# Row products of layers 0 to 2 as plain f32 matmuls, and d rows from transposes

## What was changed

The copies of the layer-0 and layer-2 sums, and of the turned layer-1 input, out of PSUM are now one ScalarE copy in f32 (`evacuate`); the VectorE subtraction (`evacuate_lo`) is gone, and so is the split of the weights. A row product is one f32 matmul in place of three f32r ones. The d rows, formerly products of a broadcast weight column with the split input, are transposes of a broadcast column of `h1s`, the layer-1 rows as copied to SBUF. The turned layer-1 input has its own buffer `h1t` and no longer shares `u` with layer 2. The order of the steps on all engines, and of the side banks, is made anew; of that only a part is shown.

```diff
@@ ScalarE @@
-            def evacuate_hi(b, step, h, dst, done):
-                if step == "hT" and exists(b - 3):
-
-                    wait(act, *filled("L2p1", b - 3))
-                    wait(act, moments_done, b - 2)
+            def evacuate(b, step, h, dst):
                 k, n = side(f"{step}{h}", b)
                 act.wait_ge(side_full[k], n + 1)
                 nc.scalar.activation(dst[:, h * HALF:(h + 1) * HALF], side_bank[k][:, :],
-                                     ACT.Copy).then_inc(done, 1)
+                                     ACT.Copy).then_inc(side_free[k], 1)
...
             def stage_h1(b, k):
                 wait(act, h1_lo_done, b)
                 wait(act, s_ready, b)
+                if exists(b - 1):
+                    wait(act, *filled("D1", b - 1))
@@ VectorE @@
-            def evacuate_lo(b, step, h, hi, lo, hi_done):
-
-                k, n = side(f"{step}{h}", b)
-                dve.wait_ge(hi_done, 2 * b + h + 1)
-                cols = slice(h * HALF, (h + 1) * HALF)
-                nc.vector.tensor_tensor(lo[:, cols], side_bank[k][:, :], hi[:, cols].bitcast(f32),
-                                        ALU.subtract).then_inc(side_free[k], 1)
...
             def split_u2(b):
                 wait(dve, h_ready[2], b + 1)
-                user = min(b + 2, B - 1) if known(b) else b + 2
-                wait(dve, *filled("D1", user))
-                wait(dve, *filled("h1_2", user))
+                wait(dve, moments_done, b)
+                if exists(b - 1):
+                    wait(dve, *filled("L2p1", b - 1))
@@ TensorE @@
-            def rows_out(b, step, prop, h, r_hi, r_lo):
+            def rows_out(b, step, prop, h, ot, w):
 
                 wait(pe, *drained(f"{prop}{h}", b))
                 bank, full = take(f"{step}{h}", b)
                 for q in range(HT):
-                    block_ = slice((h * HT + q) * P, (h * HT + q + 1) * P)
-                    last = product(bank[:, q * P:(q + 1) * P], ot_hi[:, block_], ot_lo[:, block_], r_hi[:, :], r_lo[:, :])
+                    last = nc.tensor.matmul(bank[:, q * P:(q + 1) * P], ot[:, (h * HT + q) * P:(h * HT + q + 1) * P],
+                                            w[:, :], start=True, stop=True)
...
                 for q, i in enumerate(H1_TILES[k]):
-                    last = product(bank[:, q * (C + 2):(q + 1) * (C + 2)], u_hi[:, i * P:(i + 1) * P],
-                                   u_lo[:, i * P:(i + 1) * P], w1_hi[:, :], w1_lo[:, :])
+                    last = nc.tensor.matmul(bank[:, q * (C + 2):(q + 1) * (C + 2)], h1t[:, i * P:(i + 1) * P],
+                                            w1a[:, :], start=True, stop=True)
...
             def l1_rows(b, h):
 
-                wait(pe, *drained(f"hT{h}", b))
-                cols = slice(h * HALF, (h + 1) * HALF)
+                wait(pe, *drained(f"h1_{h + 1}", b))
                 bank, full = take(f"D{h}", b)
-                product(bank[:, :], w1_hi[:, C + 1:C + 2].broadcast_to([P, P]),
-                        w1_lo[:, C + 1:C + 2].broadcast_to([P, P]),
-                        u_hi[:, cols], u_lo[:, cols]).then_inc(full, 1)
+                for q in range(HT):
+                    i = h * HT + q
+                    last = turn(bank[:, q * P:(q + 1) * P], h1s[:, i, C + 1:C + 2].broadcast_to([P, P]))
+                last.then_inc(full, 1)
...
             def iteration(t):
-                turn_p(t - 1, 2)
-                rows_out(t + 1, "L0w", "L0p", 1, w0t_hi, w0t_lo)
-                l1_project(t, 0)
+                l1_project(t, 1)
                 turn_p(t - 1, 3)
-                l1_project(t, 1)
+                rows_out(t + 1, "L0w", "L0p", 1, ot0, w0t)
+                attend(t - 1, 0)
                 l1_rows(t, 0)
-                attend(t - 1, 0)
-                l1_rows(t, 1)
                 l1_project(t, 2)
                 turn_p(t - 1, 4)
                 turn_p(t - 1, 5)
+                l1_rows(t, 1)
                 attend(t - 1, 1)
```

More of the change, by code:

```diff
@@ L34 @@
 STAGES = 3
[L37 to L45, removed]
+FILL_STEPS = [("L0p0", 0), ("L0p1", 0), ("L0w0", 0), ("L0w1", 0), ("L0p0", 1), ("hT0", 0), ("L0p1", 1), ("L0w0", 1),
+              ("hT1", 0), ("h1_0", 0)]
+SIDE_STEPS = [("h1_1", 0), ("L0w1", 1), ("D0", 0), ("h1_2", 0), ("D1", 0), ("L2p0", -2), ("L2p1", -2), ("L2w0", -2),
+              ("L2w1", -2), ("hT0", 1), ("hT1", 1), ("BT0", -1), ("L0p0", 2), ("BT1", -1), ("L0p1", 2), ("L0w0", 2),
+              ("h1_0", 1)]
+DRAIN_STEPS = [("h1_1", 7), ("D0", 7), ("h1_2", 7), ("D1", 7), ("L2p0", 5), ("L2w0", 5), ("L2p1", 5), ("L2w1", 5),
+               ("BT0", 6), ("BT1", 6), ("L2p0", 6), ("L2p1", 6), ("L2w0", 6), ("L2w1", 6), ("BT0", 7), ("BT1", 7),
+               ("L2p0", 7), ("L2w0", 7), ("L2p1", 7), ("L2w1", 7)]
 SIDE_BANK = {"BT0": 1, "BT1": 0, "D0": 1, "D1": 0, "L0p0": 0, "L0p1": 1, "L0w0": 0, "L0w1": 1, "L2p0": 1, "L2p1": 0,
-             "L2w0": 1, "L2w1": 0, "h1_0": 0, "h1_1": 0, "h1_2": 1, "hT0": 0, "hT1": 1}
+             "L2w0": 1, "L2w1": 0, "h1_0": 1, "h1_1": 0, "h1_2": 0, "hT0": 0, "hT1": 1}
 H1_TILES = (range(0, 3), range(3, 6), range(6, 8))
@@ L190, in build @@
         d2_row = sb("d2_row", [P, N])
-        prod = sb("prod", [P, N])
+        h1t = sb("h1t", [P, N])
         tm = sb("tm", [P, 4, N])
[L193 to L196, removed]
+        w0t = sb("w0t", [P, C])
+        w1a = sb("w1a", [P, C + 2])
         ident_r = sb("ident_r", [P, P], f32r)
@@ L283, in drained @@
             return side_free[k], n + 1
+        W_STEPS = 14
         LN_STEPS = [11, 10, 10]
@@ L526, in fill @@
                 coefficients(1, 1)
[L527 to L530, removed]
             def iteration(t):
-                bias_xb(t - 1)
[L534 to L540, removed]
+                g_low(t + 2)
+                bias_xc(t + 2)
+                h1_low(t)
+                coefficients(t - 1, 2)
+                u2_low(t - 1)
+                coefficients(t + 2, 1)
+                coefficients(t + 3, 0)
+                bias_xb(t - 1)
             def drain():
+                h1_low(B - 1)
+                coefficients(B - 2, 2)
+                u2_low(B - 2)
+                bias_xb(B - 2)
                 coefficients3(0)
-                bias_xb(B - 2)
                 coefficients3(1)
@@ L714, in fill @@
                 apply_norm(0, 0)
+                evacuate(0, "L0p", 0, ot0)
                 apply_norm(1, 0)
-                evacuate_hi(0, "L0p", 0, ot_hi, o0_hi)
-                evacuate_hi(0, "L0p", 1, ot_hi, o0_hi)
+                evacuate(0, "L0p", 1, ot0)
                 apply_norm(0, 1)
[L719 to L722, removed]
+                evacuate(1, "L0p", 0, ot0)
+                evacuate(0, "hT", 0, h1t)
+                evacuate(1, "L0p", 1, ot0)
+                evacuate(0, "hT", 1, h1t)
                 stage_h1(0, 0)
+                stage_h1(0, 1)
+                stage_h1(0, 2)
+                spread_d(0, 0)
+                spread_d(0, 1)
             def iteration(t):
[L726 to L733, removed]
+                exponential(t - 1, 7)
+                apply_norm(t + 1, 1)
+                read_moments(t - 2)
                 pt_high(t - 1, 5)
-                exponential(t - 1, 7)
-                read_moments(t - 2)
+                evacuate(t - 2, "L2p", 0, ot2)
                 evacuate_av(t - 1, 0)
-                apply_norm(t + 1, 1)
-                evacuate_hi(t - 2, "L2p", 0, ot_hi, o2_hi)
                 spread_hw(t - 2)
                 exponential(t, 0)
-                evacuate_hi(t - 2, "L2p", 1, ot_hi, o2_hi)
+                evacuate(t - 2, "L2p", 1, ot2)
                 pt_high(t - 1, 6)
@@ L753, in iteration @@
                 evacuate_av(t - 1, 1)
+                evacuate(t + 2, "L0p", 0, ot0)
+                split_h1(t)
                 exponential(t, 4)
-                evacuate_hi(t + 2, "L0p", 0, ot_hi, o0_hi)
-                split_h1(t)
                 exponential(t, 5)
-                evacuate_hi(t + 2, "L0p", 1, ot_hi, o0_hi)
+                evacuate(t + 2, "L0p", 1, ot0)
+                pt_high(t, 2)
                 stage_h1(t + 1, 0)
-                pt_high(t, 2)
-            def drain():
[L764 to L771, removed]
+                stage_h1(t + 1, 1)
+                pt_high(t, 3)
+                apply_norm(t - 1, 2)
+                spread_d(t + 1, 0)
+                stage_h1(t + 1, 2)
+                exponential(t, 6)
+                spread_d(t + 1, 1)
+                pt_high(t, 4)
+            def drain():
                 pt_high(B - 2, 5)
@@ L797, in drain @@
                 pt_high(B - 1, 5)
+                evacuate_av(B - 1, 0)
+                pt_high(B - 1, 6)
+                spread_hw(B - 2)
+                evacuate(B - 2, "L2p", 0, ot2)
                 exponential(B - 1, 7)
-                spread_hw(B - 2)
-                evacuate_hi(B - 2, "L2p", 0, ot_hi, o2_hi)
-                pt_high(B - 1, 6)
```

(167 more changed lines are left out.)

151 lines of the change are left out of this document (56 added, 95 removed).

## What the kernel has to compute

```python
# h = relu(layernorm(x)) before each layer
# layer 0: A_hat = adj + I; d = rowsum(A_hat)**-0.5
x = x + einsum('nm,bmc->bnc', d[:, None] * A_hat * d[None, :], h) @ W.T + b
# layer 1: masked attention
h1 = h @ w
e = leaky_relu((h1 @ a_src)[:, :, None] + (h1 @ a_dst)[:, None, :], 0.2)
x = x + softmax(where(adj > 0, e, -inf), -1) @ h1
# layer 2
res = (h @ w_i)[:, :, None] + (h @ w_j)[:, None, :] + adj * w_r + g_b
x = x + einsum('bij,bjd->bid', res, h) @ weight + bias
# layer 3: x_all = h, adj h, adj^2 h, adj^3 h, and the last three once more
x = x + einsum('bnik,iok->bno', x_all, weight_1)
```

## The kernel as it stood

| | before |
|---|---|
| Median of 3 runs | 861.13 us (858.05 to 861.57) |
| Profiled execution, its own time | 862.26 us |
| Span of the profiled execution | 860.4 us |
| TensorE busy | 797.1 us (93%) |
| VectorE busy | 551.5 us (64%) |
| ScalarE busy | 387.0 us (45%) |
| GpSimd busy | 225.4 us (26%) |
| 425 to 485 us: TensorE, VectorE busy, granted clock | 47.77 us, 54.43 us, 0.86 |
| 605 to 860 us (layer 3): TensorE, VectorE busy, granted clock | 252.00 us, 74.12 us, 1.00 |

### One profiled run, no edit

The page is one execution under the profiler, slowest core; times in us unless marked ns, Lnnn a source line. Parts: engine busy times, 40 slices in busy tenths (PEclk is TensorE's granted clock), DMA queues, the critical chain, the costliest instruction groups (busy, mean ns, idle before and its releaser), DMA issues.

```text
span 860.4 us, 13013 instructions
## 1 busy us (share of the span) xinstructions
PE 797.1 (93%) x4513; PEld 690.3 (80%) x4513; DVE 551.5 (64%) x1435; ACT 387.0 (45%) x794; POOL 225.4 (26%) x385
## 2 busy tenths in 40 slices
PE   4597888999999999999889698999999999999998
PEld 4486788988988889988888686788888888888886
DVE  4534888898998999989989986742233543222211
ACT  5433667565755675647662657521121542111100
POOL 2441223634343435353151354200101110000000
PEclk7597699999999999999989799999999999999999
DMA  7010020100111011000100121030000001000011
GB/s 264 8 50 26 1 74 1 50 26 24 49 49 31 18 49 50 27 25 26 50 1 27 45 99 50 1 108 15 1 1 12 25 26 37 1 1 0 1 50 49
DMA packets 24020, 31.09 MB, mean 36 GB/s; under 512 B 1312, under 2 KB 18720, under 8 KB 23968
## 3 DMA queue, kind: packets, MB, share of 16 engines
q1 hardware_dynamic: 23968, 30.41, 10.2%
HBM read 17.83 MB, written 12.58 MB: 35 GB/s over the span
## 4 chain that ended last, share of the span: by engine, by line
PE 74%; DVE 9%; issue 8%; POOL 5%; ACT 2%; DMA 1%; SPq 1%; DVEq 0%; POOLq 0%; ACTq 0%
PE tr L1583 30%; PE side L1402 7%; PE side L1409 7%; PE side L1411 7%; PE pv_bank L1495 4%; PE tr L1373 3%; DVE tm L997 2%; PE side L1424 2%; PE side L1426 2%; PE side L1425 2%; POOL g_lo L474 2%; DVE xb L1092 2%; PE tr L1424 1%; PE tr L1426 1%; PE tr L1425 1%
## 5 line engine op out<-in xcount | busy, mean ns | idle before, releaser
L1583 PE MATMUL tr<-uu_hi,at_lo 128*128 128x512 f32 x384 | 149.9, 390 | 0.0
L1583 PE MATMUL tr<-uu_lo,at_hi 128*128 128x512 f32 x384 | 149.5, 389 | 0.0
L1583 PE MATMUL tr<-uu_hi,at_hi 128*128 128x512 f32 x384 | 149.4, 389 | 0.0
L709 ACT ACTIVATE uu_hi<-v 128x512 fp32r<-128x512 f32 x32 | 20.2, 632 | 153.2 <-DVE v L1153 153.2
L1153 DVE TENSOR_TENSOR v<-tr,v 128x512 f32<-128x512 f32 x32 | 22.1, 692 | 104.2 <-PE tr L1583 104.2
L1006 DVE CUSTOM_DVE_ANT_0 tm<-mask,tm 128x1024 f32<-128x1024 bf16 x64 | 86.5, 1367 | 0.5
L1373 PE MATMUL tr<-ident,tm 128*128 128x128 f32 x512 | 72.3, 291 | 15.1 <-DVE pt_lo L1014 8.9
L645 ACT ACTIVATE tm<-tm,dm 128x1024 f32<-128x1024 f32 x64 | 73.5, 1149 | 25.0 <-DVE dm L1006 23.2
L1583 PEld LDWEIGHTS tr<-uu_lo,at_hi 128*128 128x128 f32 x384 | 72.1, 188 | 14.9
L1583 PEld LDWEIGHTS tr<-uu_hi,at_lo 128*128 128x128 f32 x384 | 72.1, 188 | 14.9
L1583 PEld LDWEIGHTS tr<-uu_hi,at_hi 128*128 128x128 f32 x384 | 72.1, 188 | 14.9
(11 more groups left out here) (173 smaller groups left out, 1872.2 us busy)
## 6 DMA issues: line engine op xcount, KB each, us to landing
a_nat<-in_adj SPq DMA_DIRECT2D x8, 512.0 KB, 8.2
x_scratch<-xa SPq DMA_DIRECT2D x8, 512.0 KB, 4.6
xb<-x_scratch SPq DMA_DIRECT2D x8, 512.0 KB, 3.3
x_scratch<-xb SPq DMA_DIRECT2D x8, 512.0 KB, 2.6
xg<-x_scratch SPq DMA_DIRECT2D x8, 512.0 KB, 5.7
out<-xg SPq DMA_DIRECT2D x16, 256.0 KB, 2.3
xc<-in_x SPq DMA_DIRECT2D x7, 512.0 KB, 3.9
tm<-in_x SPq DMA_DIRECT2D x1, 512.0 KB, 9.4
```

Source lines behind the costliest of these rows:

```text
L1583: last = nc.tensor.matmul(ring[n % 4][:, :], w[:, j, i * P:(i + 1) * P], m[:, j, :], start=(j == 0 and w is at_lo), stop=(j == T - 1 and m ...
```

## Timing with the edit

Faster: a run takes 1.2% less time than it did.

The changed kernel takes 849.89 us (median of 4 runs, 848.42 to 850.24) against 860.16 us for the kernel before in the same comparison: ratio 0.9879, 95% interval 0.9853 to 0.9905. That is 10 us gained where 24 were forecast. The profiled execution took 850.24 us, with a span of 848.4 us.

A forecast was written before the change was run, and what follows sets the result against it. The prediction took TensorE to bound the repeated iterations. Savings of 2.6 us on products and 0.6 us on d rows made 3.2 us a batch, up to 26 us over eight; less new waits, 24 us, giving 837 us, range 826 to 850.

The forecast's parts named there:

- the direction: Whole kernel: the change makes it faster, chance 0.88; within half a per cent 0.07, slower 0.05.
- the likeliest engine: Repeated iterations: TensorE bounds them, busy 59.11 of 60 us, with VectorE at 56.57.
- the sum: TensorE work per batch: 2.6 us less from 24 products and 0.6 us less from the d rows, together 3.2 us.
- a little was taken off: Whole kernel: a small deduction for new waits, from up to 26 us for eight batches to 24 us.
- The products' cost: Row products on TensorE: 0.22 us plain against 0.32 split, a saving counted as 0.11 each, 24 a batch, 2.6 us.
- TensorE bounds the iteration, so TensorE time taken out shortens it: Iterations of about 55.2 us: removing 3.2 us of TensorE time a batch shortens them if VectorE shrinks and no new wait appears.
- Fill and drain should give about as much: Fill and drain, where TensorE waits: shorter chains and less VectorE work give about the full iterations' saving, 3.2 us a batch.
- the longer way to the d rows: Strongest opposing case: d rows wait for copied layer-1 rows, stalling VectorE, then TensorE; at 4 us a batch, 868 us.

## Afterwards

### Why the prediction was wrong

It had the direction and the likeliest engine, 837 us with a range of 826 to 850; the kernel took 849.89 us, inside the range by 0.1 us, which is luck. The gain was 10 us of 24. The step that failed is the value of the sum outside the full iterations: 12.8 us were summed for fill and drain, before a little was taken off, and 2 came.

**The cause of the measured gain.** It lies in the four full iterations, which take 54.1 us and not 56.5, 9.8 us of the 12.0 by which the profiled span fell. There it is the work taken off TensorE and off VectorE, each only in part, together with the new order of the steps. With TensorE's removed work put back alone the kernel took 859.04 us, and an iteration rose by 1.8 us. With VectorE's alone it took 858.80 us; of that an iteration has only 1.0 us, and the drain, where the change itself had gained nothing, 4.4 us. The order's part shows when the d rows are plain f32 matmuls in both: with the old order an iteration took 55.4 us, with the new one 54.3, and the transposes then gave 0.2 more.

**The products' cost: right, a little large.** The forecast took 0.22 us for a plain 128-column product from the two products of the moments' spread, against 0.32 for the split one, and four plain products measured 0.89 us. Half of the d rows as transposes took 0.44 us, against 0.41 from the transposes of the probabilities. But 0.32 less 0.22 us is a saving of 0.10, and I had counted 0.11 for each of the 24 products; with the d rows at 0.44 a half a batch saves 2.9 us of TensorE's time and not 3.2. Its busy time in an iteration fell by 2.8 us.

**"TensorE bounds the iteration, so TensorE time taken out shortens it": right in the main, sized too high.** TensorE was busy 59.11 of 60 us, and VectorE 56.57. I took the larger number as the limit and the other as slack of 3 us. TensorE is indeed busy for all but 0.9 us of an iteration before and 1.3 us after. But the engines' ordered lists wait on each other, and with less work on one, waits for the others grow: of 3.3 us of TensorE work put back into an iteration 1.8 came through, of 4.1 us of VectorE work 1.0. A full iteration fell by 2.4 us and not by 3.2, about 3 us less over four of them. VectorE didn't become idle either: it was busy 55.08 of 60 us afterwards.

**"Fill and drain should give about as much": wrong, the step that failed.** I counted 3.2 us for each of eight batches, but only four iterations are full. Fill and drain gave 2.1 and -0.3 us, about 11 us less than was counted for four batches (12.8 us). In the fill TensorE's busy time up to 185 us fell from 148.7 us (37.38 + 56.55 + 54.76) to 139.7, but a single wait of 9.6 us for the layer-1 norm of batch 1 appeared, where TensorE had waited 4.8 us before. In the drain 143.7 us stayed 143.9, though TensorE was busy 4.1 us less. With TensorE's work put back the drain took 142.3 us, at a granted clock of 0.95 and not 0.93, and with VectorE's 4.4 us more: TensorE's time alone doesn't set the drain.

**The order and the d rows: a cost that I had put into one sentence.** The forecast named the longer way to the d rows as the danger, with 868 us. It was real: with the new operations in the old order the kernel took 872.26 us, and TensorE waited 23.7 us for the copied layer-1 rows. The new order hides that wait (1.8 us left in all). It isn't free: with the plain products and single copies alone, in the old order and with the d rows as f32 matmuls that wait for no copy, the kernel took 846.35 us. There fill and drain gained 7.4 and 3.3 us (a fill counted from its first layer-0 matmul; 2.8 us by that count in the changed kernel), so that the hope for them was nearly right for the products, though part of it may be TensorE's granted clock, 0.92 and 0.94 against 0.88 and 0.90. The new order with those same d rows took 847.90 us, with 2.7 us more in the fill and 2.7 more in the drain and 1.1 us less in each iteration. The transposes then added 1.9 and 0.9 us to fill and drain for 0.2 us an iteration. The change as a whole thus shows no advantage over its first part alone; whether it is worse stays open, since the intervals of these ratios overlap (0.9838, 0.9856 and 0.9879 of the time before).

What stays open is which entry of the new lists makes fill and drain longer. For the fill the traces give two candidates, on the way to the ScalarE step for which TensorE waited 9.6 us. The changed kernel:

```profile
74.58 1.65 DVE L914 BATCH_NORM_STATS2 st<-xa 128x6 f32<-128x128 f32 x8
76.95 0.21 POOL L290 TENSOR_TENSOR lt<-st 128x8 f32<-128x8 f32 x1 [0.26 <-issue]
82.36 0.96 POOL L312 TENSOR_TENSOR nb<-lt,rstd 128x8 f32<-128x8 f32 x1
83.35 3.19 ACT L592 ACTIVATE xa<-xa,nb,rstd 128x128 f32<-128x128 f32 x8 [5.20 <-POOL nb L312]
```

The old order with d by f32 matmuls:

```profile
71.74 1.65 DVE L919 BATCH_NORM_STATS2 st<-xa 128x6 f32<-128x128 f32 x8
73.89 0.21 POOL L290 TENSOR_TENSOR lt<-st 128x8 f32<-128x8 f32 x1 [10.35 <-issue]
77.25 0.20 POOL L312 TENSOR_TENSOR nb<-lt,rstd 128x8 f32<-128x8 f32 x1
77.99 3.18 ACT L593 ACTIVATE xa<-xa,nb,rstd 128x128 f32<-128x128 f32 x8
```

First, TensorE's new list has two of the three layer-1 product steps of batch 0 ahead of the second half of batch 1's row product, and VectorE's statistics of batch 1 start 2.8 us later (1.9 us, counted from the first layer-0 matmul). Second, GpSimd then takes 6.4 us for the coefficients (76.95 to 83.32 us) and not 3.6, while VectorE's scores run. ScalarE's norm stands ahead of the first exponential in both lists; in the old order it does not wait, in the changed kernel 5.2 us. Moving one entry alone was not tried, and what lengthens the drain was not looked for.

### What to carry to other kernels

- Where two engines are both over 90% busy and work through ordered lists, price the removal on each by a fraction of its work, not by all of it on the busier one; here a microsecond of TensorE put back cost about 0.55 us of an iteration and one of VectorE 0.25. The fractions hold for one order of the lists: in the old order 2.3 us less of TensorE's busy time and the same six VectorE subtractions gone gave only 1.2 us.
- Count a saving only over the stages in which it can act: in the fill here a shorter step became a longer wait (4.8 us before, 9.6 us after), and the granted clock of fill and drain, 0.87 to 0.95, differed from kernel to kernel.
- A change that comes with a new order of the lists is two changes. Ask what the operations do in the old order, and test the dependency that forced the new one apart from the rest.

### What the runs showed of the hardware

A plain f32 matmul is cheaper than three f32r ones at 128 columns (0.22 against 0.32 us) but not at 512. The two instructions of one plain product of 512 columns, in the kernel with the d rows as f32 matmuls, took 0.85 us from start to the next work, where a split product of three took 3 x 0.23 us, 0.69:

```profile
113.16 1.02 PE L1427 MATMUL side<-h1t,w1a 128*128 128x512 f32 x2
114.01 1.26 PE L1328 MATMUL tr<-ident,tm 128*128 128x128 f32 x10
```

The Trainium skill, page "FP8 and Floating Point Precision", section "TensorE Precision Notes", says that true FP32 takes four passes through the array. At 512 columns the trace about agrees (0.85 us is 3.7 times the 0.23 us of one f32r matmul); at 128 columns it does not: 0.22 us is two times the 0.11 us of one f32r matmul.

Where tiles lie in SBUF matters to TensorE. With a new tile of 144 bytes a partition ahead of the others the 512-column matmuls of layer 3 started 0.234 us apart, with one of 256 bytes 0.227, and the part behind the last moments product took 324.1 against 315.3 us. The two kernels differ in nothing but that tile. Why a shift does this is not shown.

VectorE and GpSimd get in each other's way. In the changed kernel the step `leaky`, which reads two SBUF tiles, starts beside GpSimd's subtraction and takes 3.38 us instead of 1.27:

```profile
194.40 3.23 POOL L470 TENSOR_TENSOR g_lo<-hn,g_hi 128x1024 fp32r<-128x1024 f32 x1 [8.91 <-DVE g_hi L937]
```

```profile
195.33 3.38 DVE L964 SCALAR_TENSOR_TENSOR tm<-d_row,s_col 128x1024 f32<-128x1024 f32 x1
...
201.99 1.27 DVE L964 SCALAR_TENSOR_TENSOR tm<-d_row,s_col 128x1024 f32<-128x1024 f32 x1
```

It ends 1.1 us behind GpSimd's (198.71 against 197.63 us), about its own time. The Trainium skill, page "SBUF — State Buffer", section "SBUF: two separate sides", says that the port pair which the two share is locked for a whole instruction, also against a VectorE operation with two SBUF inputs where GpSimd's reads SBUF; the trace agrees. In the full iterations the step's mean was 1548 ns, against 1278 in the kernel before; the node scores of layer 2, 282 ns and not 420, gave about as much of VectorE's time back.
